# Audio layer on one core: the second bias moves from a matmul into VectorE's rounding, the low-pass taps are prepared by two engines, loads wait for other landings, the last stores use two queues, and the engines' work is put in a new order

### What does this kernel compute?

```python
def afb1d_low(y, h0):                      # twice, along the 375 rows: 375 -> 191 -> 99
    yp = pad(y, p // 2, p - p // 2)
    return conv(yp, h0, stride=2)          # per channel
def float2fix(x): return round(x * 256) / 256
def pwlin_gelu(x):                         # linear interpolation of GELU, 33 points in [-4, 4]
    ...
def reference(x, h0, W_qkv, w1, b1, w2, b2):   # x: 32 x 375 x 256
    h = low_pass(low_pass(x))              # 32 x 99 x 256
    q, k, v = split(layernorm(h) @ W_qkv.T)
    h = h + softmax(q @ k.T / 16) @ v
    a = float2fix(layernorm(h) @ w1 + b1)  # 256 -> 1024
    a = float2fix(float2fix(pwlin_gelu(a)))
    return h + float2fix(a @ w2 + b2)      # 1024 -> 256
```

### What was edited?

- `b2` is transposed together with `b1` into a column per output half. The bias matmul at the end of `down` goes, with the tiles that it read. `round_out` moves from ScalarE to VectorE, as one instruction that adds the bias and the rounding constant.
- The low-pass taps are copied by ScalarE and VectorE, a side each. VectorE compares offsets before the taps land, and multiplies after, in whole tiles in place of four slices.
- The first attention weights are loaded once the taps have landed, the second half of group 0 once the first two blocks have, the value weights once the other two have, and `w1` once the first attention weights have.
- `transposed_b1` goes ahead of the opening's filler matmuls (`keep_busy`), of which there are more.
- The last stores are spread over the queues of SyncE and ScalarE. Groups 5 and 6 are finished after the last interpolation of group 7, in separate accumulators.
- The lists of all engines are in a new order.

The core of the diff:

```diff
             load_half(0)
+            sp.wait_ge(h0_in, 16)
+            sp.dma_start(wqkv_raw[:, 0:2 * DC, :], wqkv_v[:, 0:2 * DC, :]).then_inc(qkv_in, 16)
             sp.wait_ge(x_lead[0], 16 * BLOCKS // 2)
-            sp.dma_start(wqkv_raw[:, 0:2 * DC, :], wqkv_v[:, 0:2 * DC, :]).then_inc(qkv_in, 16)
+            load_half(1)
             sp.wait_ge(x_rest[0], 16 * BLOCKS // 2)
-            load_half(1)
+            sp.dma_start(wqkv_raw[:, 2 * DC:3 * DC, :], wqkv_v[:, 2 * DC:3 * DC, :]).then_inc(wv_in, 16)
             sp.wait_ge(qkv_in, 16)
-            sp.dma_start(wqkv_raw[:, 2 * DC:3 * DC, :], wqkv_v[:, 2 * DC:3 * DC, :]).then_inc(wv_in, 16)
-            sp.wait_ge(x_lead[1], 16 * BLOCKS // 2)
             sp.dma_start(w1_raw, w1.rearrange("(c p) f -> p c f", p=P)).then_inc(w1_in, 16)
             load(Group(1))
             sp.dma_start(w2_raw, w2.rearrange("(c p) d -> p c d", p=P)).then_inc(w2_in, 16)
...
-            store_columns(last, 1, range(BLOCKS // 2))
+            for d in range(DC):
+                store_columns(last, d, range(BLOCKS // 2))
             for ring in range(RING):
...
 
 
-            act.dma_start(b1_s[:, :], b1.rearrange("(c p) -> c p", p=P)).then_inc(small_in, 16)
+            act.dma_start(b_s[0:FC, :], b1.rearrange("(c p) -> c p", p=P)).then_inc(small_in, 16)
+            act.dma_start(b_s[FC:FC + DC, :], b2.rearrange("(c p) -> c p", p=P)).then_inc(small_in, 16)
             act.dma_start(b1_row[:, :], b1.rearrange("(a f) -> a f", a=1)).then_inc(small_in, 16)
-            act.dma_start(b2_s[:, :], b2.partition_broadcast(2)).then_inc(small_in, 16)
+            act.wait_ge(h0_in, 16)
+            copy(own_taps[0:SIDE, :], taps[0:SIDE, 0:OWN]).then_inc(first_own, 1)
...
-            def round_out(e, d):
-                act.wait_ge(fo_done, DC * e.n + d + 1)
-                after(act, ot_done, e.n)
-                nc.scalar.activation(rounded_t[:, d, :].rearrange("p (k l) -> p k l", l=LANE)[:, :, 0:BLOCK],
-                                     psB[:, d, 0:COLS].rearrange("p (k l) -> p k l", l=BLOCK),
-                                     ACT.Identity, bias=round_q[:, 0:1]).then_inc(q_ready, 1)
...
+            def store_last_blocks(e):
+                act.wait_ge(fin_ready, e.n)
+                before = (e.n - 1) % RING
                 for j in range(BLOCKS // 2, BLOCKS):
-                    act.dma_start(out_v[e.n, BLOCK * j:BLOCK * j + out_rows[j], :, d],
-                                  h1[LANE * j:LANE * j + out_rows[j], e.ring, :, d]).then_inc(stored[e.ring], 16)
+                    act.dma_start(out_v[e.n - 1, BLOCK * j:BLOCK * j + out_rows[j], :, :],
+                                  h1[LANE * j:LANE * j + out_rows[j], before, :, :]).then_inc(stored[before], 16)
+                for d in range(DC):
+                    act.wait_ge(fin_ready, e.n + 1 + d)
+                    cols = slice(d * P, (d + 1) * P)
+                    for j in range(BLOCKS // 2, BLOCKS):
+                        act.dma_start(out_v[e.n, BLOCK * j:BLOCK * j + out_rows[j], :, cols],
+                                      h1[LANE * j:LANE * j + out_rows[j], e.ring, :, cols]).then_inc(stored[e.ring], 16)
...
+            dve.wait_ge(band_steps, 2)
+            by_column, by_lane = [P, OWN, REACH], [P, TAPS, LANE]
             nc.vector.tensor_tensor(second_placed, lane_offset.unsqueeze(1).broadcast_to(by_lane),
                                     tap_number[:, :].unsqueeze(2).broadcast_to(by_lane),
                                     ALU.is_equal).then_inc(band_steps, 1)
+            dve.wait_ge(offsets_made, 3)
+            nc.vector.tensor_tensor(first_placed, column_of.unsqueeze(1).broadcast_to(by_column),
+                                    number_of.unsqueeze(2).broadcast_to(by_column),
+                                    ALU.is_equal).then_inc(band_steps, 1)
             dve.wait_ge(h0_in, 16)
-            for side in range(2):
-                rows = slice(side * SIDE, side * SIDE + MID)
-                nc.vector.tensor_copy(own_taps[rows, :], taps[rows, side * OWN:(side + 1) * OWN]
-                                      ).then_inc(band_steps, 1)
-            dve.wait_ge(band_steps, 6)
-            for k in range(OWN):
-                last = nc.vector.tensor_scalar(first_placed[:, k, :], column_of, number_of[:, k:k + 1],
-                                               own_taps[:, k:k + 1], ALU.is_equal, ALU.mult)
-            last.then_inc(band_steps, 1)
+            nc.vector.tensor_copy(own_taps[SIDE:P, :], taps[SIDE:P, OWN:TAPS]).then_inc(second_own, 1)
+            dve.wait_ge(band_steps, 4)
             nc.vector.tensor_tensor(second_placed, second_placed, taps[:, :].unsqueeze(2).broadcast_to(by_lane),
                                     ALU.mult).then_inc(band_steps, 1)
-            dve.wait_ge(band_steps, 7)
+            dve.wait_ge(first_own, 1)
+            dve.wait_ge(second_own, 1)
+            nc.vector.tensor_tensor(first_placed, first_placed, own_taps.unsqueeze(2).broadcast_to(by_column),
+                                    ALU.mult).then_inc(band_steps, 1)
...
+            def round_out(e, d):
+                dve.wait_ge(fo_done, DC * e.n + d + 1)
+                after(dve, ot_done, e.n)
+                nc.vector.tensor_scalar(rounded_t[:, d, :].rearrange("p (k l) -> p k l", l=LANE)[:, :, 0:BLOCK],
+                                        psB[:, d, 0:COLS].rearrange("p (k l) -> p k l", l=BLOCK), b2_q[:, d:d + 1],
+                                        ROUND_Q, ALU.add, ALU.add).then_inc(q_ready, 1)
+
...
             def iteration(k):
                 n, f, e = k + 2, k + 1, k + -1
                 slopes(e, 1)
+                rises(e, 1)
                 row_tops(f)
-                rises(e, 1)
+                lines(e, 1)
+                moments_of(n, 0, y[:, n.par, :, :], y_ready)
+                remainders(e, 1)
                 inverse_sums(f)
-                lines(e, 1)
                 segments(k, 0)
-                moments_of(n, 0, y[:, n.par, :, :], y_ready)
+                rests(k, 0)
                 residual(f)
-                remainders(e, 1)
                 moments_of(f, 1, h1[:, f.ring, :, :], h1_ready)
+                round_out(e, 0)
+                round_out(e, 1)
                 slopes(k, 0)
-                rests(k, 0)
-                rises(k, 0)
                 normalize(f)
                 split_x1(n)
+                finish(e)
                 segments(k, 1)
                 split_x2(f)
+                rises(k, 0)
                 lines(k, 0)
-                finish(e)
                 rests(k, 1)
                 remainders(k, 0)
 
...
                 lines(g6, 0)
-                rests(g6, 1)
                 slopes(g6, 1)
                 remainders(g6, 0)
                 rises(g6, 1)
                 segments(g7, 0)
+                round_out(g5, 0)
                 lines(g6, 1)
+                round_out(g5, 1)
+                rests(g7, 0)
+                slopes(g7, 0)
                 remainders(g6, 1)
-                rests(g7, 0)
-                finish(g5)
-                slopes(g7, 0)
+                rises(g7, 0)
                 segments(g7, 1)
-                rises(g7, 0)
+                lines(g7, 0)
+                round_out(g6, 0)
                 rests(g7, 1)
-                lines(g7, 0)
+                round_out(g6, 1)
                 slopes(g7, 1)
                 rises(g7, 1)
                 remainders(g7, 0)
                 lines(g7, 1)
+                finish(g5)
+                finish(g6)
                 remainders(g7, 1)
-                finish(g6)
+                round_out(g7, 0)
+                round_out(g7, 1)
                 finish_columns(g7, 0)
...
-                nc.tensor.transpose(psC[:, 1, 0:FC], b1_s[:, :], ident[0:FC, 0:FC]).then_inc(b1_mm, 1)
+                nc.tensor.transpose(psC[:, 1, 0:FC + DC], b_s[:, :], ident[0:FC + DC, 0:FC + DC]).then_inc(b1_mm, 1)
...
                 half, chunks, done, _ = part(e, q)
                 first, stop = half * HALF + chunks.start, half * HALF + chunks.stop
                 pe.wait_ge(g_ready, done)
-                for c in range(first, stop):
-                    for w in (w2_h, w2_l):
-                        nc.tensor.matmul(dst, w[:, c, d * P:(d + 1) * P], gl_h[:, c, :],
-                                         start=(c == 0 and w is w2_h), stop=False)
+                terms = [(c, w) for c in range(first, stop) for w in (w2_h, w2_l)]
+
+                def add(c, w):
+                    return nc.tensor.matmul(dst, w[:, c, d * P:(d + 1) * P], gl_h[:, c, :],
+                                            start=((c, w) == (0, w2_h)), stop=((c, w) == (FC - 1, w2_l)))
+
+                for c, w in terms[:-1]:
+                    add(c, w)
                 with pe.If(large_pe[0] > 0):
                     pe.wait_ge(rest_ready, done)
                     for c in range(first, stop):
```

(174 more changed lines are left out.)

117 lines of the change are left out of this document (43 added, 74 removed).

### What did one profiled run look like?

The page is one execution under the profiler, slowest core; times in us unless marked ns, Lnnn a source line. Parts: engine busy times, 40 slices in busy tenths (PEclk is TensorE's granted clock), DMA queues, the critical chain, the costliest instruction groups (busy, mean ns, idle before and its releaser), DMA issues.

```text
span 268.0 us, 4286 instructions
## 1 busy us (share of the span) xinstructions
PE 248.4 (93%) x1533; PEld 222.6 (83%) x1533; DVE 213.4 (80%) x364; ACT 209.3 (78%) x307; POOL 41.3 (15%) x68
## 2 busy tenths in 40 slices
PE   5899769989999999999999999999999999999781
PEld 5566339978889997999799979999799998988780
DVE  6535785388999969998699959996899798999932
ACT  1147588896899869986999699988998898788530
POOL 5040312020006000420024002400060004000000
PEclk9599999999999999999999999999999999999999
DMA  5889738100063023601190018101000200002012
GB/s 144 246 274 311 205 106 253 35 0 2 0 196 90 1 61 100 187 4 49 25 272 2 14 50 263 23 0 61 4 0 4 61 0 2 0 0 63 0 47 74
DMA packets 21530, 21.63 MB, mean 81 GB/s; under 512 B 1038, under 2 KB 21252, under 8 KB 21509
## 3 DMA queue, kind: packets, MB, share of 16 engines
q1 hardware_dynamic: 21274, 21.24, 27.9%
q10 hardware_dynamic: 235, 0.11, 0.2%
HBM read 18.10 MB, written 3.24 MB: 80 GB/s over the span
## 4 chain that ended last, share of the span: by engine, by line
PE 74%; DVE 10%; ACT 8%; issue 3%; DMA 1%; POOLq 1%; POOL 0%; DVEq 0%; ACTq 0%
PE psH L1161 20%; PE psB L1246 13%; PE psB L1161 7%; PE psC L1161 6%; PE psC L1215 5%; PE psA L1182 4%; PE psA L1229 4%; PE psC L1191 2%; PE psB L1191 2%; ACT gl_h L414 2%; PE psA L1261 2%; DVE g L956 1%; DVE seg L963 1%; PE psC L1222 1%; ACT kq L501 1%
## 5 line engine op out<-in xcount | busy, mean ns | idle before, releaser
L1246 PE MATMUL psB<-gl_h,w_h 128*128 128x400 f32 x128 | 45.8, 358 | 2.7 <-ACT gl_h L414 2.7
L1161 PE MATMUL psH<-x_h,w_h 128*128 128x400 f32 x128 | 46.5, 364 | 1.6 <-ACT kq L501 1.5
L1161 PE MATMUL psH<-x_h,w_l 128*128 128x400 f32 x128 | 44.1, 344 | 0.0
L1246 PE MATMUL psB<-gl_h,w_l 128*128 128x400 f32 x128 | 44.0, 344 | 0.0
L1161 PE MATMUL psH<-x_l,w_h 128*128 128x400 f32 x128 | 43.9, 343 | 0.0
L501 ACT ACTIVATE kq<-psH,b_q 128x400 int32<-128x400 f32 x64 | 37.3, 594 | 4.4 <-PE psH L1161 3.1
L367 POOL TENSOR_TENSOR vareps<-moments,eps 128x4 f32<-128x4 f32 x14 | 11.6, 831 | 161.6 <-DVE moments L887 161.6
L1161 PEld LDWEIGHTS psH<-x_h,w_h 128*128 128x128 f32 x128 | 24.0, 188 | 7.9 <-issue 5.0
L956 DVE SCALAR_TENSOR_TENSOR g<-kq,g 128x1600 f32<-128x1600 int32 x16 | 29.2, 1825 | 0.5
L963 DVE SCALAR_TENSOR_TENSOR seg<-g 128x1600 int32<-128x1600 f32 x16 | 29.0, 1814 | 0.1
L949 DVE TENSOR_TENSOR g<-g 128x1600 f32<-128x1600 f32 x16 | 29.0, 1811 | 0.0
(11 more groups left out here) (154 smaller groups left out, 524.2 us busy)
## 6 DMA issues: line engine op xcount, KB each, us to landing
xs<-in_x SPq DMA_DIRECT2D x14, 512.0 KB, 5.7
xs<-in_x SPq DMA_DIRECT2D x7, 448.0 KB, 4.1
xs<-in_x SPq DMA_DIRECT2D x7, 384.0 KB, 7.4
out<-h SPq DMA_DIRECT2D x21, 100.0 KB
g<-in_L_ffn_w SPq DMA_DIRECT2D x2, 1024.0 KB, 7.5
xs<-in_x SPq DMA_DIRECT2D x4, 256.0 KB, 4.6
out<-h SPq DMA_DIRECT2D x7, 96.0 KB
seg<-in_L_attn_W_qkv SPq DMA_DIRECT2D x1, 512.0 KB, 3.8
```

The lines of the kernel that those rows point to most:

```text
L1161: last = nc.tensor.matmul(dst, lhs(a, c), rhs(b, c), start=(n == 0), stop=(n == len(terms) - 1))
L1246: nc.tensor.matmul(dst, w[:, c, d * P:(d + 1) * P], gl_h[:, c, :], start=(c == 0 and w is w2_h), stop=False)
```

### How fast was the old version?

| | |
|---|---|
| time, median of 3 | 269.51 us (268.9 to 269.81) |
| the profiled execution: time, span | 269.81 us, 268.0 us |
| busy share of the span: TensorE / weight loads / VectorE / ScalarE / GpSimd | 93% / 83% / 80% / 78% / 15% |
| chain that ended last | TensorE 74%, VectorE 10%, ScalarE 8%, issue 3% |
| granted TensorE clock, mean | 0.986 |

### What did the forecast say?

TensorE was taken to bound the kernel between opening and closing, VectorE the closing. Terms of -1.8, -1.5 and +0.1 summed to -3.2 us on 269.5 us; predicted 266.4 us, between 263.8 and 269.4 us.

### What happened to the run time?

The kernel needs nearly the same time, 0.40% more.

The changed kernel takes 271.10 us (median of 20, 270.2 to 274.35), the kernel before 270.18 us in the same number of runs. The ratio is 1.0040, 95% interval 1.0022 to 1.0058: about 1.1 us slower. The forecast was 3.1 us faster. Three of the changed kernel's 20 executions, and some of its variants', took 2 to 3 us more than the rest, so medians are compared. The profiled execution took 271.09 us, with a span of 269.3 us (before: 268.0).

What follows compares the result with a forecast made beforehand.

Steps and rivals of the forecast that it cites:

- -1.8 in the iterations: Five iterations: two bias matmuls of 0.18 us each go, 0.36 us per iteration, 1.8 us in all.
- -1.5 in the opening: Opening: query-key product at the upper clock level saves 1.5 us; shorter low pass offsets added filler and bias-load wait.
- +0.1 in the closing: Closing, VectorE the limit: +1.2 us up to group 7's last interpolation, then 0.36 and about 0.7 us given back.
- more filler would keep the clock up and save 1.5 us of the query-key product: Opening: with more filler ahead the clock stays up and the 3.12 us product takes about half, saving 1.5 us.
- the wait and the filler cost as much as the shorter low pass gives back: Opening: the low pass's gain taken as equal to the cost of added filler and bias-load wait; no size given.
- the new order keeps the roundings from being waited for: Iterations: condition for the 0.36 us saving, with VectorE at about 25.9 of 28.2 us after gaining two roundings.
- The rival that I named: VectorE's fixed release order stalls TensorE's output transposes 0.6 us per iteration, filler delays opening 1 us: about 271.0 us; slower 0.11.
- four roundings in (+2.4): Closing: four roundings of groups 5 and 6 stand ahead of group 7's last interpolation on VectorE, +2.4 us.
- one finish out (-1.2): Closing: one finish of 1.22 us goes behind group 7's last interpolation, which leaves +1.2 us ahead of it.
- -1.1 us, from the bias matmuls and the shorter queue of stores: Closing, behind the last interpolation: last bias matmuls give back 0.36 us, the shorter store queue about 0.7 us.
- a new order leaves the clock alone: Closing: the prediction states no clock change there and gives no term for one.
- the -0.7 us for the queue: Closing's end: four stores in place of six that took 2.41 us give back about 0.7 us.

### Why was the prediction wrong?

**The outcome and its main cause.** The forecast was -3.1 us; its terms were -1.8 in the iterations, -1.5 in the opening and +0.1 in the closing, which add up to -3.2. Measured were -0.5, -0.2 and +2.0 in the two profiled executions, +1.1 us by the ratio. So all three terms missed, by 1.3, 1.3 and 1.9 us. The largest single cause of the slower time is the transpose of the biases at the head of TensorE's list, which holds back the fillers and all behind them. With it alone put back behind the low-pass matrix the kernel took 268.20 us in place of 271.10, and 0.9% less than the kernel before. The second is the closing, with a fallen clock and a pile of stores at its end.

**The opening: the mechanism was right, its price was not.** I held that more filler would keep the clock up and save 1.5 us of the query-key product, and that a shorter low pass would pay for the filler and for the wait for the bias load. The clock was up there: 1.00 where it had been 0.50, at 1.2 GHz, and the product took 1.73 us in place of 3.12. The low pass gave back 0.86 us (1.93 to 1.07). But the wait and the filler cost 2.28 us: the first low pass began at 11.32 us in place of 9.04. With three more fillers ahead of it the product ended at 15.22 us in place of 15.06, so the gains of both were used up. By the first iteration the changed kernel was 0.23 us ahead; where that came from isn't shown.

The step that failed is that the wait and the filler cost as much as the shorter low pass gives back: I took it for a term without working it out. The bias load landed at 4.75 us, and only then did the 16 fillers begin, in 5.24 us, so 0.33 us each, the spacing of the lower level. The matrix that they held back had been ready since 6.7 us. Rows of the kernel before would have shown it:

```profile
1.34 4.01 PE L1114 MATMUL psC<-ones 128*128 128x400 f32 x13 [1.34 <-DVE ones L722]
...
1.64 0.27 ACTq L419 DMA_DIRECT2D b_s<-in_L_ffn_b  x1
```

The third bias load is issued at 1.64 us, the taps load of 4 KB took 2.9 us to land, and a filler takes 4.01 / 13 = 0.31 us: the estimate is 1.64 + 2.9 + 16 x 0.31 = 9.5 us for the end of the fillers. The low-pass matrix behind them began at 10.07 us.

The Trainium skill, in "TensorE: Matmul & The Clock Gate", section "Back-to-back issue gap", puts the distance of lone matmuls at their columns over 1.2 GHz when cold, by which 400 columns are an estimated 0.333 us. The 16 fillers here took 0.33 us each, which agrees. The Trainium skill, in "DMA: Bandwidth & Descriptors", section "Anatomy of one DMA — SWDGE (gpsimd) path", gives a transfer that GpSimd issues a fixed part of about 2.0 us whatever its size. The 4 KB bias load here was issued by ScalarE, so the figure is not for its path; it took 3.1 us from its issue. As an input to the first instruction of a list a load is waited for from the start: the first filler began at 4.99 us, and at 1.34 us with the transpose put back.

**The iterations: -1.8 us forecast, -0.5 us measured.** The two bias matmuls went, and with them 0.36 us of each 28.56 us; an iteration then took 28.46 in the mean, not 28.2. I had said that the new order must keep the roundings from being waited for. It didn't. The timeline of the changed kernel late in its third iteration:

```profile
141.78 1.14 DVE L970 TENSOR_SCALAR rounded_t<-psB,b_q 128x400 f32<-128x400 f32 x2
...
142.64 0.34 PE L1166 MATMUL psH<-x_h,w_l 128*128 128x400 f32 x1
143.02 1.06 PE L1196 MATMUL psB<-ident,xn 128*128 128x128 f32 x8
```

Both roundings stand behind group f's residual and moments in VectorE's list and end at 142.92; TensorE's transposes, which overwrite the same accumulator, begin at 143.02, 0.38 us after the matmul before them where 0.18 is usual. That is 0.20 us lost. The waits of the weight loads (in total, times, longest) show it once in each of the five iterations:

```profile
PEld psB L1196 <- DVE rounded_t L970: 1.8, 5, 0.4
```

These 0.4 us each are counted from the end of the load before, and what a wait costs is the part of the distance between the two matmuls that is above 0.18 us. The distance was 0.38 to 0.43 us in the five iterations, so the price is 1.1 us of the 1.3 that were missing; the other 0.2 us stay open. The kernel before had no such wait for a rounding in its iterations. The step that failed is that the new order keeps the roundings from being waited for. The rival that I named, a stall of 0.6 us per iteration, was of this kind but three times too large; the delay of the opening that I paired with it did not come as a loss of 1 us, but as a gain that was eaten.

**The closing: +0.1 us forecast, +2.0 measured.** Up to group 7's last interpolation I counted four roundings in (+2.4) and one finish out (-1.2), which makes +1.2; it was +0.7. With these roundings moved back to ScalarE (and the second bias left out in them) the kernel took 271.27 us and gained nothing, and VectorE then waited for ScalarE's GELU (0.69 and 0.49 us in two places). So the 0.7 us is not shown to be the roundings' price on VectorE; how it splits between the two engines and the new order stays open.

Behind the last interpolation I forecast -1.1 us, from the bias matmuls and the shorter queue of stores, and it was +1.3. Two things hid behind each other. One is the clock. In the kernel before, TensorE transposed group 6 in the gap before the last 16 matmuls:

```profile
255.76 1.03 PE L1261 MATMUL psA<-ident,rounded_t 128*128 128x128 f32 x8
```

The new order did that earlier and left 1.8 us idle, and 1.0 us after the 16 had begun the granted clock fell to 0.50, 1.2 GHz, so the 16 took 4.74 us. Nine fillers in the gap kept it at 1.00 and the 16 at 3.20 us, the last finish ended 1.4 us sooner, and the kernel still took 271.10 us. The other is the stores. The finish of group 5 had been put behind the last interpolation, so three groups' stores went out from 257.1 us on, where the kernel before had sent group 5's from 242.8:

```profile
242.75 17.07 SPq L282 DMA_DIRECT2D out<-h  x8
```

With the fillers and without group 5's stores the span fell from 269.2 to 267.4 us, and the time to 269.86 us. With the fillers and group 5 finished and stored early, the span again ended 4.5 us behind the last finish, where it had been 6.1 with the fillers alone. So with the clock up the stores held the end at about 269.2 us. With the stores out of the way and the clock down, the estimate is 264.5 + 4.5 = 269.0 us; that was not run. Curing one showed nothing because the other stood at the same mark. The steps that failed are two: that a new order leaves the clock alone, which I put at nothing, and the -0.7 us for the queue, which counted the issues at the end of one queue (2.41 to 1.75 us) and not what had been pushed into it shortly before. From the last finish to the end of the span it took 4.8 us before and after.

### What carries over to other kernels?

An instruction at the head of an in-order list inherits the latest load that it waits for, and so does the filler behind it; start the filler at once, and put what needs a load behind what doesn't. When a wait moves to the front and is said to be paid for by a gain, work out the new start time from the load's landing and the filler's length, at the clock that it runs at. When a fix shows nothing, look for a second limit at the same mark before dropping the cause, and remember that work moved behind the critical chain takes its stores with it.

### What did the runs show of the hardware?

- The granted clock reads 1.00 in the window from 4.9 to 10.0 us of the changed kernel, while the fillers in it took 0.33 us each, where the same matmul takes 0.18 at the upper level. At the start of a program the spacing tells more than that column.
- In the changed kernel an idle stretch of 1.8 us ahead of the last 16 matmuls was followed by a fall to 0.50 about 1.0 us after they had begun; with the gap filled it did not fall. An idle stretch of the same length, from 248.8 to 250.5 us, was not followed by a fall.
- The stores still to be moved can set the end: with the gap filled and 1.22 MB moved from 255 us on, the span ended 6.1 us behind the last finish; without group 5's stores, with 0.81 MB, 4.5 us.
